# Drawing the edges of a row in two steps from 16 sections, and a graph loop in groups of seven slots

### Which function is being tuned?

```python
edge_index = jax.random.randint(ks[6], (2, N_EDGES), 0, B * N, jnp.int32)   # 262144 edges, 0 to 16383
...
src, dst = edge_index[0] + loops, edge_index[1] + loops     # "+" stands for concatenation
e = leaky_relu(a_src[src] + a_dst[dst], 0.2)
ee = exp(e - e_max[dst])
alpha = ee / (segment_sum(ee, dst) + 1e-16)
agg = segment_sum(h[src] * alpha, dst) + b_gat              # 4 heads of 4 values
```

### What does the change do?

The row is cut into 16 sections of 128 edges. In one batch VectorE draws 16 edges of every section (two times eight) into a list of 256 candidates; then it draws that list out, 16 edges a round, for as many rounds as the fullest row needs. The number of batches is read from the fullest section of any row, the number of rounds from the fullest row. The graph loop takes groups of seven slots in place of eight, still four groups in its body, and its trips are the drawn groups of 16, times batches, times four, over seven, rounded up.

```diff
@@ -193,9 +193,12 @@
 
 
 
-    SORTS = 2
-    SC = EC // SORTS
-    SLOTS = 8
+    SECTIONS = 16
+    SC = EC // SECTIONS
+    BATCH = 16
+    BATCHES = SC // BATCH
+    CANDIDATES = SECTIONS * BATCH
+    SLOTS = 7
     DEPTH = 4
     LEAD = 2
     EP = EC + (LEAD + DEPTH) * SLOTS
@@ -205,9 +208,11 @@
     edge_dlo = sb("edge_dlo", [P, EP], BF16)
     edge_dhi = sb("edge_dhi", [P, EP], BF16)
     last_edges = sb("last_edges", [LOW, HIGH])
-    eights = sb("eights", [P, SORTS], I32)
+    batches = sb("batches", [P, 2], I32)
+    starts = sb("starts", [P, BATCHES + 1], I32)
     trips = sb("trips", [P, 1], I32)
-    MAX_TRIPS = EC // SLOTS // DEPTH
+    MAX_ROUNDS = EC // 16
+    MAX_TRIPS = -(-EC // (SLOTS * DEPTH))
 
     def tokens_and_keys():
         ctx = ExitStack()
@@ -232,8 +237,9 @@
         lo_masks = local("lo_masks", [P, 2, COUNTED // 2, QUADS, 2], I32)
         hi_masks = local("hi_masks", [P, 2, QUADS, COUNTED], I32)
         counted_edges, picks = local("counted_edges", [P, P]), local("picks", [P, 2, LOW])
-        top8, spare = [local("top8_%d" % c, [P, 8]) for c in range(SORTS)], local("spare", [1, SORTS + 1])
-        count, most = local("count", [P, SORTS]), local("most", [P, SORTS])
+        candidates = local("candidates", [P, 2, SECTIONS, 8])
+        top8, spare = [local("top8_%d" % c, [P, 8]) for c in range(2)], local("spare", [1, 4])
+        counts, count, most = local("counts", [P, SECTIONS]), local("count", [P, 2]), local("most", [P, 2])
         tok_loaded = mark("tok_loaded")
         rows_in = [mark("rows_in0"), mark("rows_in1")]
         padded_clear, edges_in, rows_read, cols_ready, patches_done, gelu_done = (
@@ -242,7 +248,7 @@
             mark(n) for n in ("counted", "most_known", "masks_ready", "masks_used", "counts_copied", "counts_sorted",
                               "picks_ready"))
         dve_done, consts_done, pool_done = mark("dve_done"), mark("consts_done"), mark("pool_done")
-        sort_done = [mark("sort_done") for c in range(SORTS)]
+        picked8, drawn8 = mark("picked8"), mark("drawn8")
 
         def by_digit(x, e):
 
@@ -293,7 +299,7 @@
             nc.gpsimd.affine_select(out=ident[:], in_=ident[:], compare_op=ALU.not_equal, fill=1.0, base=0,
                                     pattern=[[-1, P]], channel_multiplier=1).then_inc(consts_done, 1)
 
-            pool.wait_ge(counted, 1)
+            pool.wait_ge(counted, 2)
             nc.gpsimd.partition_all_reduce(most[:], count[:], P, bass.bass_isa.ReduceOp.max).then_inc(most_known, 1)
 
         @block.tensor
@@ -410,7 +416,9 @@
             def make_keys():
                 chain.step(nc.vector.tensor_scalar(fits, src, float(T - 1), None, ALU.is_lt))
                 chain.step(nc.vector.scalar_tensor_tensor(fits, dst, float(T), fits, ALU.is_lt, ALU.mult))
-                nc.vector.tensor_reduce(count[:], fits.rearrange("p (s c) -> p s c", s=SORTS), AX.X, ALU.add).then_inc(counted, 1)
+                chain.step(nc.vector.tensor_reduce(counts[:], fits.rearrange("p (s c) -> p s c", s=SECTIONS), AX.X, ALU.add))
+                nc.vector.tensor_reduce(count[:, 0:1], counts[:], AX.X, ALU.max).then_inc(counted, 1)
+                nc.vector.tensor_reduce(count[:, 1:2], counts[:], AX.X, ALU.add).then_inc(counted, 1)
                 chain.step(nc.vector.scalar_tensor_tensor(key, dst, 4096.0, src, ALU.mult, ALU.add))
                 chain.step(nc.vector.scalar_tensor_tensor(key, key, 1.0, fits, ALU.add, ALU.mult))
                 chain.step(nc.vector.tensor_scalar(key, key, -1.0, None, ALU.add))
@@ -428,26 +436,43 @@
             make_masks(5)
 
             dve.wait_ge(most_known, 1)
-            chain.step(nc.vector.tensor_scalar(eights[:], most[:], 7.0, 8.0, ALU.add, ALU.max))
-            chain.step(nc.vector.tensor_scalar(eights[:], eights[:], 3, None, ALU.arith_shift_right))
-            chain.step(nc.vector.tensor_reduce(count[:, 0:1], eights[:], AX.X, ALU.max))
-            chain.step(nc.vector.tensor_copy(eights[:, 0:1], count[:, 0:1]))
-            chain.step(nc.vector.tensor_scalar(count[:, 0:1], count[:, 0:1], float(SORTS), None, ALU.mult))
-            chain.step(nc.vector.tensor_scalar(trips[:], count[:, 0:1], float(DEPTH - 1), None, ALU.add))
-            chain.step(nc.vector.tensor_scalar(trips[:], trips[:], 2, None, ALU.arith_shift_right))
-            n_eights = dve.value_load(eights[0:1, 0:1], min_val=1, max_val=SC // 8)
-            sections = [key[:, c * SC:(c + 1) * SC] for c in range(SORTS)]
-            with dve.Fori(0, n_eights) as i:
-                for c, part in enumerate(sections):
-                    nc.vector.max(top8[c][:], part).then_inc(sort_done[c], 1)
-                for c, part in enumerate(sections):
-                    dve.wait_ge(sort_done[c], i * 2 + 1)
-                    nc.vector.memset(spare[:, c:c + 1], 0.0)
-                    nc.vector.tensor_copy(order[:, ds((i * SORTS + c) * 8, 8)], top8[c][:])
-                    nc.vector.match_replace(part, top8[c][:], part, -1.0).then_inc(sort_done[c], 1)
-                for c in range(SORTS):
-                    dve.wait_ge(sort_done[c], i * 2 + 2)
-                nc.vector.memset(spare[:, SORTS:SORTS + 1], 0.0)
+            chain.step(nc.vector.tensor_scalar(most[:], most[:], float(CANDIDATES), 1.0, ALU.min, ALU.max))
+            chain.step(nc.vector.tensor_scalar(batches[:], most[:], BATCH - 1.0, None, ALU.add))
+            chain.step(nc.vector.tensor_scalar(batches[:], batches[:], 4, None, ALU.arith_shift_right))
+            chain.step(nc.vector.tensor_copy(count[:], batches[:]))
+            for j in range(BATCHES + 1):
+                nc.vector.tensor_scalar(starts[:, j:j + 1], count[:, 1:2], float(j), None, ALU.mult)
+            chain.step(nc.vector.tensor_tensor(count[:, 0:1], count[:, 0:1], count[:, 1:2], ALU.mult))
+
+            chain.step(nc.vector.tensor_scalar(count[:, 0:1], count[:, 0:1], 4.0, 6.0, ALU.mult, ALU.add))
+            chain.step(nc.vector.tensor_scalar(trips[:], count[:, 0:1], 586.0, None, ALU.mult))
+            chain.step(nc.vector.tensor_scalar(trips[:], trips[:], 12, None, ALU.arith_shift_right))
+            n_batches = dve.value_load(batches[0:1, 0:1], min_val=1, max_val=BATCHES)
+            sections = [key[:, c * SC:(c + 1) * SC] for c in range(SECTIONS)]
+            drawn = candidates[:].rearrange("p a s e -> p (a s e)")
+            with dve.Fori(0, n_batches) as b:
+                for a in range(2):
+                    for c, part in enumerate(sections):
+                        ins = nc.vector.max(candidates[:, a, c], part)
+                    ins.then_inc(picked8, 1)
+                    dve.wait_ge(picked8, b * 4 + (2 * a + 1))
+                    nc.vector.memset(spare[:, 2:3], 0.0)
+                    for c, part in enumerate(sections):
+                        ins = nc.vector.match_replace(part, candidates[:, a, c], part, -1.0)
+                    ins.then_inc(picked8, 1)
+                    dve.wait_ge(picked8, b * 4 + (2 * a + 2))
+                    nc.vector.memset(spare[:, 2:3], 0.0)
+                first = dve.value_load(starts[0:1, ds(b, 1)], min_val=0, max_val=MAX_ROUNDS - 1)
+                last = dve.value_load(starts[0:1, ds(b + 1, 1)], min_val=1, max_val=MAX_ROUNDS)
+                with dve.Fori(first, last) as i:
+                    for h in range(2):
+                        nc.vector.max(top8[h][:], drawn).then_inc(drawn8, 1)
+                        dve.wait_ge(drawn8, i * 4 + (2 * h + 1))
+                        nc.vector.memset(spare[:, h:h + 1], 0.0)
+                        nc.vector.tensor_copy(order[:, ds((i * 2 + h) * 8, 8)], top8[h][:])
+                        nc.vector.match_replace(drawn, top8[h][:], drawn, -1.0).then_inc(drawn8, 1)
+                        dve.wait_ge(drawn8, i * 4 + (2 * h + 2))
+                        nc.vector.memset(spare[:, 3:4], 0.0)
 
             make_masks(6)
             make_masks(7)
@@ -962,9 +987,9 @@
          placed_ready, summed, pool_passed, dve_done2) = (mark2(n) for n in (
              "idx_ready", "got_free", "hot_ready", "turned", "turned_copied", "picks_done", "picks_read", "exp_wanted",
              "exp_given", "placed_ready", "summed", "pool_passed", "dve_done"))
-        HALF, HALF_SLOTS = TILES // 2, SLOTS // 2
+        HALF, SLOT_PARTS = TILES // 2, (slice(0, 4), slice(4, SLOTS))
         PICK_BANK = (2, 6)
-        message = [bank(PICK_BANK[q], 2).rearrange("p (j c) -> p j c", c=P)[:, :, TILES * HEADS:TILES * HEADS + FIELDS]
+        message = [bank(PICK_BANK[q], 2).rearrange("p (j c) -> p j c", c=P)[:, 0:SLOTS, TILES * HEADS:TILES * HEADS + FIELDS]
                    for q in range(2)]
         block = inner.enter_context(nc.Block())
 
@@ -1027,8 +1052,8 @@
                     pe.wait_ge(turned_copied, g1 + (LEAD - 1))
                     turn(q + LEAD)
                     for j in range(SLOTS):
-                        if j % HALF_SLOTS == 0:
```

(14 more changed lines are left out.)

### Where does the old version spend its time?

How to read it: one execution, slowest core, us unless ns; L and a number is a source line. 1 busy time by engine, 2 the same in 40 slices (tenths; PEclk the granted TensorE clock), 3 DMA queues, 4 the chain that set the end, 5 groups by cost and what they waited for, 6 DMA issues and landing times. The chain is left out here.

```text
span 1189.2 us, 18369 instructions
## 1 busy us (share of the span) xinstructions
PE 897.6 (75%) x7177; PEld 641.6 (54%) x7177; DVE 787.6 (66%) x1532; ACT 340.0 (29%) x541; POOL 203.4 (17%) x193
## 2 busy tenths in 40 slices
PE   0998297954988894674666984557899899878996
PEld 0887257953877774233464533454588455533332
DVE  6898935245888886676983697954332688625556
ACT  3434032121111111421004102032421566564551
POOL 2000050005777770000000471000000000000000
PEclk9999597556999998787757897755895799977998
DMA  9860003001000110003102300000000000000001
GB/s 213 149 115 17 1 4 92 19 0 15 9 8 8 8 8 0 1 1 89 54 0 54 90 0 1 1 1 1 1 1 1 1 2 2 2 1 1 1 1 29
DMA packets 47539, 29.66 MB, mean 25 GB/s; under 512 B 22376, under 2 KB 46952, under 8 KB 47208
## 3 DMA queue, kind: packets, MB, share of 16 engines
q1 hardware_dynamic: 43368, 27.31, 10.4%
q0 software_dynamic: 4096, 1.32, 1.6%
HBM read 27.51 MB, written 1.10 MB: 24 GB/s over the span
## 5 line engine op out<-in xcount | busy, mean ns | idle before, releaser
L987 POOL DMA_INDIRECT got<-node_table,idx x128 | 128.8, 1006 | 37.4 <-issue 34.0
L1033 PE MATMUL psum<-placed,is_lo 128*128 128x260 f32 x512 | 120.6, 395 | 16.3 <-DVE placed L1115 16.3
L1033 PEld LDWEIGHTS psum<-placed,is_lo 128*128 128x128 f32 x512 | 99.0, 196 | 35.1 <-DVE placed L1115 19.8
L321 PE MATMUL psum<-hi_masks,lo_masks 128*128 128x128 fp8e4 x1024 | 60.1, 223 | 26.5 <-DVE hi_masks L405 26.5
L1115 DVE TENSOR_TENSOR placed<-is_hi,psum 128x2080 f32<-128x2080 f32 x32 | 72.8, 2317 | 2.5 <-DVE psum L1108 2.2
L321 PEld LDWEIGHTS psum<-hi_masks,lo_masks 128*128 128x128 fp8e4 x1024 | 59.4, 100 | 27.8 <-DVE hi_masks L405 26.9
L1380 ACT ACTIVATE e_hidden<-psum,w_f3b 128x832 f32<-128x832 f32 x64 | 58.1, 951 | 47.2 <-PE psum L1323 47.2
L309 PE MATMUL psum<-by_col,w_tok 64*64 64x204 f32 x800 | 38.3, 348 | 32.4 <-ACT by_col L360 30.8
L1323 PE MATMUL psum<-edge_src,padded 64*128 64x416 f32 x256 | 59.2, 581 | 3.7 <-DVE e_gates_turned L1432 2.0
L1337 PE MATMUL psum<-e_hidden,w_f3w 128*64 128x416 f32 x256 | 53.0, 536 | 0.0
L309 PEld LDWEIGHTS psum<-by_col,w_tok 64*64 64x64 f32 x800 | 32.5, 140 | 37.1 <-issue 32.8
(11 more groups left out here) (492 smaller groups left out, 1967.2 us busy)
## 6 DMA issues: line engine op xcount, KB each, us to landing
rows<-in_x SPq DMA_DIRECT2D x48, 224.0 KB, 6.7
w_mine<-in_L_ffn_routed SPq DMA_DIRECT2D x64, 129.0 KB, 2.0
got<-node_table,idx POOLq DMA_INDIRECT x128, 2.7
padded<-in_L_ffn_W SPq DMA_DIRECT2D x17, 64.0 KB, 2.2
e_dst<-in_L_ffn_edge_index SPq DMA_DIRECT2D x1, 1024.0 KB, 4.9
e_src<-in_L_ffn_edge_index SPq DMA_DIRECT2D x1, 1024.0 KB, 7.4
w_tok<-in_L_tok_weight SPq DMA_DIRECT2D x2, 400.0 KB, 9.0
w_f1wd<-in_L_ffn_Wd SPq DMA_DIRECT2D x2, 256.0 KB, 3.9
```

The source lines that it names most:

```text
L321: mm = nc.tensor.matmul(bank(4)[:, 0:P], lo[:, P * j:P * (j + 1)], hi[:, :, 8 * j:8 * j + 8], start=(c == 0 and j == 0), stop=(c == COUNTI ...
L987: nc.gpsimd.indirect_dma_start(got[q][:, j, :], None, table, bass.IndirectOffsetOnAxis(ap=idx[q][:, j:j + 1], axis=0)).then_inc(gathered[q ...
L1033: mm = nc.tensor.matmul(bank(4 + k)[:, 0:260], is_lo[q][:, j, :], placed[q % 2][:, j, k * HALF:(k + 1) * HALF, :].rearrange("p t f -> p (t ...
```

### How fast was the old version?

| | before |
|---|---|
| median of 3 runs | 1196.36 us (1191.72 to 1197.21) |
| profiled execution, its own time | 1190.95 us |
| its span in the profile | 1189.2 us |
| mean granted TensorE clock | 0.832 of full speed |
| PE, DVE, ACT, POOL busy | 897.6, 787.6, 340.0, 203.4 us |

### Faster or slower?

The edit saved 2.6% of the run time.

| | before | after |
|---|---|---|
| median, 4 runs each | 1196.12 us (1191.72 to 1197.21) | 1163.13 us (1161.16 to 1164.51) |
| ratio after to before | | 0.9744, 95% interval 0.9704 to 0.9784 |
| profiled execution, its own time | 1190.95 us | 1161.16 us |
| span in the profile | 1189.2 us | 1159.4 us |
| mean granted TensorE clock | 0.832 | 0.834 |

The kernel is faster by 33 us by the medians, and by 29.8 us between the two profiled spans. In a later comparison the same changed kernel took 1163.80 us against 1192.29 us, a ratio of 0.9757 (0.9718 to 0.9796), which is 28.5 us.

The account below looks back on a forecast made before the run. The prediction took GpSimd's gathers to pace the graph loop and VectorE's drawing to hold up TensorE. From 1196 us it took 20 us for the loop and 4 us for the drawing, giving 1172 us, range 1162 to 1182 us.

Parts of the forecast that it names:

- GpSimd's gathers set the pace of the loop, so a slot less is worth a gather: Graph loop: GpSimd issues 128 gathers in 16 groups of eight and stays the limit; each group loses one gather, 1.25 us.
- The fullest row has 97 to 112 edges, so seven rounds and four trips: Graph loop: fullest of 128 rows should hold about 105 edges; seven rounds of 16, four trips, still 16 groups.
- the two ways to end slower: Row above 112 edges: 20 groups of 8.8 us, about 1208 us; section above 16: double rounds. Slower by over 0.5%: chance 0.07.
- A group loses 1.25 us, 20 us in all: Graph loop: one gather less per group, 10.08/8 = 1.25 us, times 16 groups is 20 us.
- The drawing gains 4 us, 39 against 43: Drawing on VectorE's path, TensorE idle behind it: about 43 us before, 39 us after, so 4 us less.
- The 32 pairs over 128 elements: Drawing from the sections on VectorE: 32 MAX8 and 32 MATCH_REPLACE8, at most 0.288 us each, say 17 us.
- the seven rounds: Drawing from the candidate list on VectorE: 14 steps over 256 elements, about 1.3 us each, 19 us in all.
- the loads and the added set-up: Drawing on VectorE: register loads and more set-up, 3 us.
- The sum: Whole kernel: 1196 us less 20 for the graph loop and 4 for the drawing, 1172 us.

### Why was the prediction right, and which terms were small?

The main cause of the gain is the number of gathers that GpSimd issues in the graph loop: 112 in place of 128, which took the loop from 167.5 to 146.6 us from first to last gather, 20.9 us less. The second is the drawing on VectorE, 6.3 us shorter with its set-up. Together these are 27.2 us, where 24 were forecast; the medians fell by 33 us in one comparison and 28.5 us in another. The 1163.13 us lie 1 us inside the low end of the forecast range of 1162 to 1182 us, so the mechanism is better borne out than the number.

- *GpSimd's gathers set the pace of the loop, so a slot less is worth a gather.* Shown. With one unread gather added to each group, and all else of VectorE and TensorE left at seven slots, the loop took 166.7 us, 20.1 more than with seven. With one gather taken out of each group (the seventh slot left zero) it took 130.1 us, 16.5 less; there VectorE's own work filled the group too.
- *The fullest row has 97 to 112 edges, so seven rounds and four trips.* Shown by the counts: 14 MAX8 on the list of candidates and 112 gathers in 16 groups. Neither of the two ways to end slower, a row above 112 edges or a section above 16, came to pass: the sections were drawn in one batch of 32 MAX8.
- *A group loses 1.25 us, 20 us in all.* The group read for it, 10.08 us long (an eighth of which is 1.26 us), was one of the quick ones, in which no gather took longer than 0.97 us. Between the first and last start of VectorE's logit step, over 15 groups, a group takes (447.0 - 288.1) / 15 = 10.59 us before and (414.1 - 274.7) / 15 = 9.29 us after: 1.30 us, times 16 is 20.8 us.
- *The drawing gains 4 us, 39 against 43.* This is the term that was sized too small. Before, it took 42.9 us from the first MAX8 to the next masks, and 35.9 us after. The 32 pairs over 128 elements took 15.1 us where 17 were said, the seven rounds 19 us as said, and the loads and the added set-up 2.4 us where 3 were said. Instructions of one kind that follow each other without a wait overlap: 16 MAX8 of 277 ns each took 3.19 us, 0.20 us apiece. The Trainium skill, VectorE: DVE Perf Modes, section on the TRN2 errata, gives 58 cycles plus one per element (fewer in the faster modes) for an instruction from SBUF to SBUF, and says that a single one takes longer, with about 150 cycles of fixed time. At the 0.96 GHz of that page the trace is near both: 0.20 us apiece are 128 + 63 cycles, and 277 ns are 128 + 138.
- *The sum has no term for anything else.* Yet 4.2 us of the difference between the two profiled executions lay in the attention stage, between the drawing and the graph stage, which the change does not touch. The first reading, that TensorE's shorter wait for the masks (21.0 against 26.5 us) kept its clock up, fell. With the short drawing and groups of eight the stage took 107.7 us, as before; with the long drawing and groups of seven 103.3 us; and the changed kernel itself took 103.4 us in one execution and 107.8 us in another. All eight profiles show one of two times, 103.3 to 103.4 us (three) or 107.6 to 107.8 us (five), and neither the drawing nor the groups decide which. The 2.0 us by which the drawing began earlier are in part such scatter: in the second execution of the changed kernel it began 1.2 us earlier than before (87.01 against 88.24). What sets the clock's fall from one execution to the next stays open, and so does why the part behind the last gather took 748.4 to 748.9 us in three profiles (the changed kernel twice, and with a gather less in each group) and 743.9 to 745.8 us in the five others.

Neither half of the change gives the loop's gain alone. The two-step drawing with groups of eight was worth 8.6 us, since its list of 112 slots is still rounded up to 16 groups of eight. Groups of seven with the drawing of before were 12.3 us slower, since a list of 128 needs 20 groups of seven. Drawing from 16 sections into one list makes the list as long as the fullest row in steps of 16, 112; seven slots times four groups, 28, then divides it without a rest.

How much of the whole time's difference beyond 27 us belongs to the change can't be told from these runs: the kernel before ran between 1186.55 and 1197.21 us, the changed one between 1154.64 and 1169.24 us. An added 7 us of VectorE work after the drawing lengthened that stage by 7.0 us in the trace and the median by 0.7 us only, within an interval of 0.4%; so what the drawing's 6.3 us are worth in the whole time is shown only by the 8.6 us (interval 6.6 to 12.4) of the short drawing with groups of eight.

### What carries over to other kernels?

Where a loop runs in whole bodies over a list whose length is set by the data, work out what rounding costs: list, group and body together decide the number of trips, and a change of one alone can lose. Find the engine that paces the loop by giving it one more and one less of its own steps, with the work of the others as it is; the one less also shows how near the next limit is, here 1.0 us a group (9.29 to 8.33). Read a loop's period over all its groups and not from one.

### What did the runs show of the hardware?

One gather in nearly every group is held up by VectorE. The timelines of GpSimd and of VectorE in the changed kernel, two groups:

```profile
331.91 1.37 POOL L1012 DMA_INDIRECT got<-node_table,idx  x1 [0.30 <-issue]
...
341.15 1.38 POOL L1012 DMA_INDIRECT got<-node_table,idx  x1 [0.30 <-issue]
```

```profile
332.38 0.34 DVE L1098 TENSOR_TENSOR is_hi<-lane_index,edge_dhi 128x182 f32<-128x182 f32 x1
...
333.06 4.01 DVE L1139 TENSOR_TENSOR placed<-is_hi,psum 128x2080 f32<-128x2080 f32 x2 [0.16 <-DVE psum L1133]
...
341.63 0.34 DVE L1098 TENSOR_TENSOR is_hi<-lane_index,edge_dhi 128x182 f32<-128x182 f32 x1
...
342.32 4.01 DVE L1139 TENSOR_TENSOR placed<-is_hi,psum 128x2080 f32<-128x2080 f32 x2 [0.16 <-DVE psum L1133]
```

A gather takes 0.94 us, but the one that begins during VectorE's mask steps (`is_lo`, `is_hi`) takes 1.37 and 1.38 us, and ends 0.22 and 0.21 us after the copy into `placed` begins, whatever its start: 331.91 + 1.37 = 333.28 against 333.06, and 341.15 + 1.38 = 342.53 against 342.32. In this profile fourteen gathers, 1.14 to 1.67 us long, ended 0.20 to 0.23 us behind the start of `placed`; a gather that began 0.03 us before the first mask step took 0.94 us. The two mask steps have both inputs from SBUF; the product behind them (into `psum`) and `placed` take one of their two from PSUM. The Trainium skill, SBUF — State Buffer, section on who interferes with whom, says that a VectorE instruction with two SBUF inputs contends with a GpSimd instruction that reads SBUF. The held gather, which reads its indices from there, fits that: it ends 0.56 us behind the last mask step in both groups (332.38 + 0.34 = 332.72 in the first). But no run here took these inputs away, so what in these steps holds the gather is argued and not shown. With a gather less in each group it is held longer, 1.65 to 1.80 us in most groups. GpSimd and VectorE are then both without a pause worth the name, at 8.3 us a group.
